# The last attention of a four-layer kernel: probabilities turned in 32x32 blocks on VectorE and moved by DMA, instead of transposed on TensorE

**Profiler page.** How to read it: one execution, slowest core, us unless ns; L and a number is a source line. 1 busy time by engine, 2 the same in 40 slices (tenths; PEclk the granted TensorE clock), 3 DMA queues, 4 the chain that set the end, 5 groups by cost and what they waited for, 6 DMA issues and landing times. The chain is left out here.

```text
span 3218.2 us, 35697 instructions
## 1 busy us (share of the span) xinstructions
PE 2664.0 (83%) x12928; PEld 1429.9 (44%) x12928; DVE 1837.3 (57%) x4295; ACT 1180.3 (37%) x2279; POOL 424.0 (13%) x366
## 2 busy tenths in 40 slices
PE   6885772484787689799989979999969998988996
PEld 2332322132454444555554545554445555454554
DVE  5673652114777564367667257658436776725664
ACT  1432330121323143155544135535225554414552
POOL 1004315441000032000023000004100002300000
PEclk8997885686696889899999999999989999999998
DMA  7310004576110200200010100010020001010000
GB/s 235 103 28 15 14 14 145 188 246 231 55 57 7 99 1 1 79 1 1 1 53 8 66 15 1 1 41 13 7 80 1 1 1 53 7 66 1 1 1 7
DMA packets 64833, 156.39 MB, mean 49 GB/s; under 512 B 20838, under 2 KB 40934, under 8 KB 58634
## 3 DMA queue, kind: packets, MB, share of 16 engines
q1 hardware_dynamic: 56346, 143.14, 13.2%
q0 software_dynamic: 7168, 8.50, 0.9%
q10 hardware_dynamic: 1136, 2.37, 0.2%
HBM read 119.81 MB, written 29.74 MB: 46 GB/s over the span
## 5 line engine op out<-in xcount | busy, mean ns | idle before, releaser
L558 ACT ACTIVATE pbuf<-ps,least 128x512 f32<-128x512 f32 (+1 forms) x512 | 456.4, 902 | 308.9 <-DVE least L498 218.5
L567 ACT ACTIVATE work<-ps 128x512 f32<-128x512 f32 x640 | 352.6, 602 | 488.6 <-PE ps L450 488.5
L450 PEld LDWEIGHTS ps<-consts,pbuf 128*128 128x128 f32 x3072 | 339.9, 142 | 266.3 <-issue 240.6
L450 PE MATMUL ps<-consts,pbuf 128*128 128x128 f32 x3072 | 420.8, 279 | 44.2 <-DVE work L522 25.9
L434 PE MATMUL ps<-kH,qT 64*128 64x512 f32 x1536 | 397.4, 637 | 47.0 <-ACT pbuf L558 41.5
L500 DVE CUSTOM_DVE_ANT_0 ps<-ps,mask 128x1024 f32<-128x1024 f32 x256 | 309.0, 1248 | 218.4 <-PE ps L434 218.0
L587 POOL TENSOR_SCALAR pbuf<-pbuf,recip 128x512 f32<-128x512 f32 x128 | 200.1, 1574 | 1564.2 <-DVE recip L508 1564.2
L463 PE MATMUL ps<-work,vh 128*64 128x512 f32 x1536 | 357.4, 609 | 6.1 <-issue 5.3
L514 DVE TENSOR_SCALAR pbuf<-pbuf,recip 128x1024 f32<-128x1024 f32 (+1 forms) x384 | 249.3, 663 | 11.3
L434 PEld LDWEIGHTS ps<-kH,qT 64*128 64x128 f32 x1536 | 136.1, 191 | 199.5 <-issue 129.8
L1228 ACT ACTIVATE early<-ps 128x1536 f32<-128x1536 f32 x86 | 123.9, 1440 | 249.3 <-PE ps L1061 190.7
(11 more groups left out here) (329 smaller groups left out, 3301.3 us busy)
## 6 DMA issues: line engine op xcount, KB each, us to landing
early<-in_L_wgu SPq DMA_DIRECT2D x24, 768.0 KB
expert_rows<-zero_rows SPq DMA_DIRECT2D x16, 1024.0 KB, 11.4
yg<-expert_rows SPq DMA_DIRECT2D x16, 1024.0 KB, 5.9
early<-in_L_wd SPq DMA_DIRECT2D x24, 384.0 KB
arena<-in_L_wo SPq DMA_DIRECT2D x8, 1024.0 KB, 10.3
arena<-in_L_wff SPq DMA_DIRECT2D x4, 2048.0 KB, 9.4
more<-in_L_wgu SPq DMA_DIRECT2D x8, 768.0 KB
xb<-x_scratch SPq DMA_DIRECT2D x8, 512.0 KB, 7.1
```

Of the source, the lines that this page charges most:

```text
L450: last = nc.tensor.transpose(ps[:, 4 + j, c * P:(c + 1) * P], probs[n % np_][:, kc * P:(kc + 1) * P], ident)
L558: nc.scalar.activation(probs[n % np_], scores(n), ACT.Exp, bias=least[:, n % 8:n % 8 + 1], scale=-1.0, accum_out=sums[:, n % 8:n % 8 + 1]) ...
L567: nc.scalar.activation(turned_to(p, half, j), turned_from(j), ACT.Copy).then_inc(kept[half], 1)
```

**Starting point.**

| | before |
|---|---|
| time, median of 3 runs (lowest to highest) | 3222.14 us (3217.72 to 3222.67) |
| the profiled execution's own time | 3219.94 us |
| its span in the profile | 3218.2 us |
| TensorE, matmuls | 2664.0 us busy, 83% of the span |
| VectorE | 1837.3 us, 57% |
| ScalarE | 1180.3 us, 37% |
| GpSimd | 424.0 us, 13% |
| mean granted TensorE clock | 0.903 of 2.4 GHz |
| last attention, third batch element (2401 to 2656 us): TensorE, VectorE, ScalarE, GpSimd busy | 243.45, 178.06, 137.28, 0.00 us of 255 us |

**Computes.**

```python
    def _L3_xattn_ref(x, latents, mask, g1, b1, g2, b2, Wq, Wkv, Wout):
        import jax, jax.numpy as jnp
        import numpy as np
        EPS = 1e-05
        def layer_norm(x, g, b):
            mu = jnp.mean(x, axis=-1, keepdims=True)
            var = jnp.mean((x - mu) ** 2, axis=-1, keepdims=True)
            return (x - mu) * jax.lax.rsqrt(var + EPS) * g + b
        heads, dim_head = (16, 64)
        b, n, D = x.shape
        l = latents.shape[1]
        xn = layer_norm(x, g1, b1)
        ln_lat = layer_norm(latents, g2, b2)
        q = ln_lat @ Wq
        kv = jnp.concatenate([xn, ln_lat], axis=1) @ Wkv
        k, v = jnp.split(kv, 2, axis=-1)
        def to_heads(t):
            return t.reshape(t.shape[0], t.shape[1], heads, dim_head).transpose(0, 2, 1, 3)
        q, k, v = (to_heads(q), to_heads(k), to_heads(v))
        scale = 1.0 / np.sqrt(np.sqrt(dim_head)).astype(np.float32)
        weight = jnp.einsum('bhld,bhnd->bhln', q * scale, k * scale)
        full_mask = jnp.concatenate([mask, jnp.ones((b, l), dtype=bool)], axis=1)
        neg = -jnp.finfo(weight.dtype).max
        weight = jnp.where(full_mask[:, None, None, :], weight, neg)
        weight = jax.nn.softmax(weight.astype(jnp.float32), axis=-1).astype(q.dtype)
        out = jnp.einsum('bhln,bhnd->bhld', weight, v)
        out = out.transpose(0, 2, 1, 3).reshape(b, l, heads * dim_head)
        return out @ Wout
...
    x = x + jnp.tanh(g_xattn[3]) * _L3_xattn_ref(ctx_1024, _layernorm(x, axis=-1), mask_BxS2_bk0, L3_xattn_g1, L3_xattn_b1, L3_xattn_g2, L3_xattn_b2, L3_xattn_Wq, L3_xattn_Wkv, L3_xattn_Wout)
```

**Modification.** The probabilities of a pair are kept in a buffer of 4 strips of 32 partitions, and their columns are ordered so that VectorE's transpose of 32 x 32 blocks turns them in place in one instruction per pair (128 x 2048). Sixteen DMAs per pair (64 KB each) then bring each 32-row strip to the partitions where TensorE wants it, 12 issued by SyncE and 4 by ScalarE. The keys and the mask are stored in the order that this needs. The division of the first head's tile goes to GpSimd, that of the second to ScalarE. The score tiles use three double banks in turn instead of two; the value products are made per half group (256 columns), two pairs behind. ScalarE copies the projected values and the attention's output out of PSUM, VectorE the projected queries and keys. All groups but the last of the output projection are made ahead of the last value products.

```diff
@@ -587,6 +587,243 @@
                 nc.gpsimd.tensor_scalar(x, x, recip[:, n % 8:n % 8 + 1], None, mult).then_inc(probs_ready[1], 1)
     return tensor, vector, scalar, av_kept, jobs_kept, plan, divider
+def attention_moved(nc, sem, name, ps, groups, q_of, k_of, v_of, mask, probs, pts, sums, recip, least, out,
+                    jobs, slots, score_jobs):
+    per = 2 * NT
+    N = groups * NT
+    strips = P // 32
+    arrivals = strips * strips * 16
+    scores_ready = sem(name + "_scores_ready")
+    least_ready = sem(name + "_least_ready")
+    exp_ready = sem(name + "_exp_ready")
+    recip_ready = sem(name + "_recip_ready")
+    pool_divided = sem(name + "_pool_divided")
+    act_divided = sem(name + "_act_divided")
+    turned = sem(name + "_turned")
+    moved = [sem(name + f"_moved_{i}") for i in range(4)]
+    av_ready = sem(name + "_av_ready")
+    av_kept = sem(name + "_av_kept")
+    jobs_ready = {w: sem(name + "_jobs_ready_" + w) for w in "va"}
+    jobs_kept = {w: sem(name + "_jobs_kept_" + w) for w in "va"}
+    def where(n):
+        g, r = divmod(n, per)
+        return g, r // 2, r % 2
+    def scores(n):
+        b = n % 3 * 2
+        return ps[:, b:b + 2, :].rearrange("p b k -> p (b k)")
+    def unit(n):
+        return probs[n // 2 % 4][:, :, n % 2, :]
+    def keeper(job):
+        return job[2] if len(job) > 2 else "v"
+    def plan(background):
+        before, need, need_values = {}, [{}], [{}]
+        count = {"v": 0, "a": 0}
+        for n in range(groups * per):
+            g, i = divmod(n, per)
+            own = [job for job, slot in zip(jobs(g + 1), slots) if slot == i] if g + 1 < groups else []
+            before[n] = own + background.get(n, [])
+            for job in own:
+                count[keeper(job)] += job[0] is not None
+            if own:
+                done = sum(slot <= i for slot in slots)
+                if done >= score_jobs and len(need) < g + 2:
+                    need.append(dict(count))
+                if done == len(slots):
+                    need_values.append(dict(count))
+            for job in background.get(n, []):
+                count[keeper(job)] += job[0] is not None
+        return before, need, need_values, count
+    def tensor(pe, background={}):
+        before, need, need_values, _ = plan(background)
+        done = {"v": 0, "a": 0}
+        last_kind = [None]
+        def all_kept(counts):
+            for w, n in counts.items():
+                if n:
+                    pe.wait_ge(jobs_kept[w], n)
+        def project(job):
+            if job[0] is None:
+                return
+            if last_kind[0]:
+                pe.wait_ge(jobs_kept[last_kind[0]], done[last_kind[0]])
+            w = keeper(job)
+            job[0](pe).then_inc(jobs_ready[w], 1)
+            done[w] += 1
+            last_kind[0] = w
+        def score(p):
+            if p % NT == 0:
+                all_kept(need[p // NT])
+            if p:
+                pe.wait_ge(exp_ready, 2 * p - 1)
+            for kb in range(2):
+                for n in (2 * p, 2 * p + 1):
+                    g, qt, s = where(n)
+                    last = nc.tensor.matmul(scores(n)[:, kb * BANK:(kb + 1) * BANK], q_of(g, s, qt), k_of(g, s, kb),
+                                            start=True, stop=True)
+                    if kb == 1:
+                        last.then_inc(scores_ready, 1)
+        def values(h):
+            g, half = divmod(h, 2)
+            for p in (2 * h, 2 * h + 1):
+                pe.wait_ge(moved[p % 4], arrivals * (p // 4 + 1))
+            if half == 0:
+                all_kept(need_values[g])
+            if h:
+                pe.wait_ge(av_kept, h)
+            for c in range(2 * NT):
+                for s in range(2):
+                    last = nc.tensor.matmul(ps[64 * s:64 * (s + 1), 6, half * 256:(half + 1) * 256], v_of(g, s, c),
+                                            pts[:, 2 * half:2 * half + 2, :, s, c, :].rearrange("p t a q -> p (t a) q"),
+                                            start=c == 0, stop=c == 2 * NT - 1)
+            last.then_inc(av_ready, 1)
+        score(0)
+        for p in range(N):
+            if p + 1 < N:
+                score(p + 1)
+            if p >= 4 and p % 2 == 0:
+                values(p // 2 - 2)
+            for n in (2 * p, 2 * p + 1):
+                for job in before[n]:
+                    project(job)
+        def rest():
+            values(N // 2 - 2)
+            values(N // 2 - 1)
+        return rest
+    def vector(v, background={}):
+        before = plan(background)[0]
+        done = [0]
+        def keep_jobs(n):
+            for job in before[n]:
+                if job[0] is None:
+                    job[1](v)
+                elif keeper(job) == "v":
+                    v.wait_ge(jobs_ready["v"], done[0] + 1)
+                    job[1](v).then_inc(jobs_kept["v"], 1)
+                    done[0] += 1
+        def find(n):
+            v.wait_ge(scores_ready, n + 1)
+            x = scores(n)
+            nc.vector.tensor_tensor_reduce(out=x, in0=x, in1=mask, scale=1.0, scalar=FMAX, op0=add,
+                                           op1=ALU.min, accum_out=least[:, n % 8:n % 8 + 1])\
+                .then_inc(least_ready, 1)
+        def invert(n):
+            v.wait_ge(exp_ready, n + 1)
+            at = slice(n % 8, n % 8 + 1)
+            nc.vector.reciprocal(recip[:, at], sums[:, at]).then_inc(recip_ready, 1)
+        def turn(p):
+            v.wait_ge(pool_divided, p + 1)
+            v.wait_ge(act_divided, p + 1)
+            x = probs[p % 4].rearrange("p j s r -> p (j s r)")
+            nc.vector.transpose(x, x).then_inc(turned, 1)
+        find(0)
+        find(1)
+        invert(0)
+        invert(1)
+        for p in range(N):
+            if p + 1 < N:
+                find(2 * p + 2)
+                find(2 * p + 3)
+                invert(2 * p + 2)
+            turn(p)
+            if p + 1 < N:
+                invert(2 * p + 3)
+            keep_jobs(2 * p)
+            keep_jobs(2 * p + 1)
+    def move(eng, p, diagonal):
+        eng.wait_ge(turned, p + 1)
+        if p >= 4:
+            eng.wait_ge(av_ready, p // 2 - 1)
+        for a in range(strips):
+            for j in range(strips):
+                if (a == j) == diagonal:
+                    eng.dma_start(pts[32 * j:32 * (j + 1), p % NT, a, :, :, :].rearrange("p s c q -> p (s c q)"),
+                                  probs[p % 4][32 * a:32 * (a + 1), j, :, :].rearrange("p s r -> p (s r)"))\
+                        .then_inc(moved[p % 4], 16)
+    def scalar(act, background={}):
+        before = plan(background)[0]
+        done = [0]
+        def exponent(n):
+            p = n // 2
+            act.wait_ge(least_ready, n + 1)
+            if p >= 4 and n % 2 == 0:
+                act.wait_ge(moved[p % 4], arrivals * (p // 4))
+            nc.scalar.activation(unit(n), scores(n).rearrange("p (j r) -> p j r", j=strips), ACT.Exp,
+                                 bias=least[:, n % 8:n % 8 + 1], scale=-1.0,
+                                 accum_out=sums[:, n % 8:n % 8 + 1]).then_inc(exp_ready, 1)
+        def divide(n):
+            act.wait_ge(recip_ready, n + 1)
+            nc.scalar.activation(unit(n), unit(n), ACT.Copy, scale=recip[:, n % 8:n % 8 + 1]).then_inc(act_divided, 1)
+        def keep_values(h):
+            g, half = divmod(h, 2)
+            act.wait_ge(av_ready, h + 1)
+            at = slice(half * 256, (half + 1) * 256)
+            nc.scalar.activation(out[:, g, at], ps[:, 6, at], ACT.Copy).then_inc(av_kept, 1)
+        exponent(0)
+        exponent(1)
+        divide(1)
+        for p in range(N):
+            if p + 1 < N:
+                exponent(2 * p + 2)
+                exponent(2 * p + 3)
+            if p >= 5 and p % 2:
+                keep_values((p - 5) // 2)
+            for n in (2 * p, 2 * p + 1):
+                for job in before[n]:
+                    if job[0] is not None and keeper(job) == "a":
+                        act.wait_ge(jobs_ready["a"], done[0] + 1)
+                        job[1](act).then_inc(jobs_kept["a"], 1)
+                        done[0] += 1
+            if p + 1 < N:
+                divide(2 * p + 3)
+            move(act, p, True)
+        keep_values(N // 2 - 2)
+        keep_values(N // 2 - 1)
+    def divider(pool):
+        for p in range(N):
+            pool.wait_ge(recip_ready, 2 * p + 1)
+            n = 2 * p
+            nc.gpsimd.tensor_scalar(unit(n), unit(n), recip[:, n % 8:n % 8 + 1], None, mult).then_inc(pool_divided, 1)
+    def mover(sp):
+        for p in range(N):
+            move(sp, p, False)
+    return tensor, vector, scalar, divider, mover, av_kept, exp_ready, jobs_kept, plan
 def turn_job(nc, ps, ident, src, c, ready, keep_it):
@@ -2319,7 +2556,7 @@
         vh = [keep(f"vh_{i}", [P, KEYS3 // P, P]) for i in range(2)]
         work = keep("work", [P, 2 * 8 * S])
```

(59 more changed lines are left out.)

**Forecast.** The order of work between VectorE and TensorE was taken to bound the kernel: 3222 + 28 x 0.1 for groups + 56 for clock + 25 for background and stage ends = about 3305 us; predicted 3300, between 3160 and 3420.

**After the run.** Run time went up by 3.3%.

The changed kernel takes 3329.35 us (median of 10 runs, 3315.08 to 3336.6) against 3219.93 us (10 runs, 3209.4 to 3238.87): ratio 1.0328, 95% interval 1.0305 to 1.0351, so about 109 us slower. The profiled execution took 3328.99 us, with a span of 3327.3 us.

The account below looks back on a forecast made before the run.

Parts of the forecast that it names:

- projections that wait behind the turn: Two pairs per group, two projections through one PSUM bank: copy, product, scores and hand-offs follow VectorE's turn in series, 10.6 us.
- The turn: VectorE's transpose of 2048 columns per pair in the last attention: bounded by 1.5 and 2.5 us, taken as 2.2 us.
- Pairs without paired projections: Other two pairs of each group in the last attention: two minima, the turn and three hand-offs, 5.6 us each.
- The clock: TensorE idles some 5 us before a copy; a slower product and score add 3 us, in two thirds of 28 groups 56 us.
- Background work and stage ends: Longer chain at each stage's end of the last attention and paired background projections: an estimated 25 us added.
- Moves and GpSimd hidden: In the last attention's loop, DMA and GpSimd should stay hidden, having two or more pairs of slack.
- the transposes taken off TensorE: Last attention: two batches of 1.09 us per pair leave TensorE, about 269 us over 128 pairs, if nothing replaced them.

**Why the prediction was right.**

The forecast was 3300 us (its sum gave 3305), slower, by this chain: TensorE's transposes go, but each group of four pairs stays at 32.4 us because VectorE's turn of the 32 x 32 blocks and the projections come in series, and idle TensorE then runs at a lower clock. The kernel took 3329.35 us, slower by 3.3%. The direction and the deciding step came out as forecast; the sizes of several terms did not, and some of these misses cancelled. Step by step:

- **Main cause: projections that wait behind the turn.** Two pairs of a group have two projections each, which share one PSUM bank. These pairs were to take 10.6 us, since the first projection is copied out of PSUM only after the turn, the second is made only after that copy, and the next scores only after the second. They took 12.3 and 10.3 us in one group of the fourth stage (means of seven groups 11.6 and 10.5). This step decides the outcome: with the first copy merely moved ahead of the turn the kernel took 3209.76 us, and with the projections spread over the pairs 3188.61 us, both with the same moves and the same divisions, against 3329.35 us as changed and 3219.93 us before. The order of copy and turn alone thus accounts for the whole loss of 109 us.
- **Right for one of the two pairs.** Where the queries are copied behind the turn, TensorE waits 5.78 us before it makes the first keys. The pair with the second keys and the first values follows another path, which the forecast did not have: TensorE makes the value products (3.67 us) ahead of those keys, and the keys end some 0.5 us after the turn. With the copy ahead of the turn this pair still took 10.3 us. That the forecast of 10.6 us came near it is luck.
- **The turn.** Priced at 2.2 us between bounds of 1.5 and 2.5; it took 2.31 us for 128 x 2048.
- **Pairs without paired projections.** Put at 5.6 us for two minima, the turn and three hand-offs of 0.3; they took 6.5. The term left out was ScalarE's own issuing: four moves hold it some 2.5 us per pair, and the exponent behind them starts late (its tile's minimum had been read out at 3083.76 us, the exponent began at 3085.38, right behind the issues). Without those four moves such pairs took 4.9 to 5.2 us and the kernel 3266.04 us, 63 us less. So the issuing cost 1.3 to 1.6 us a pair, and the rest of the pair had been put 0.4 to 0.7 us too high.
- **The clock.** TensorE was to idle some 5 us before a second projection and then lose 3 us, in two thirds of the groups: 2 us a group. In the seven groups of the fourth stage it idled 4.0 to 5.8 us before the first keys; the keys took 3.4 to 3.8 us instead of 1.98 each time, the scores behind them 2.3 to 2.9 us instead of 1.99 in three groups, which also makes 2.0 us a group. The granted clock of the third stage went from 0.99 to 0.90. The Trainium skill, page "TensorE: Matmul & The Clock Gate", section "What's actually happening", says that the array is throttled by default and activity releases it; the slow matmuls right after the idle time agree.
- **Background work and stage ends.** Put at 25 us together. The three stages with background work for the next batch element lost 29 to 30 us, the one without 15.3, so this work cost about 3 x 14.6 = 44 us. Some 23 us of it lie in the last group of a stage, where its transposes wait for copies behind the turn, the rest in the groups before, where VectorE normalises. With the first copy of a pair ahead of the turn these three stages took 243.7 to 245.4 us and the one without 240.6, so most of this cost goes with the same order of work. Against it stands a gain that the forecast did not have: the last group of the fourth stage, without projections, took 20.4 us instead of 24.4. The same gain, taken for all four stages, makes 16 us. What lies outside the loops lost 4 us. Together that is 32 us.
- **Moves and GpSimd hidden.** No engine's wait for a moved block appears inside the loop of the changed kernel, and GpSimd's division (2.85 us) waits for the reciprocal. That held. The data were hidden, their issuing on ScalarE was not.

The sum by what was measured: the groups with projections 4 x 19.3 = 77 us (35.1 us a group instead of 32.3; the forecast had 59 us for them), and the 32 us for background work and ends (forecast 25), together 109 us. The forecast also put the transposes taken off TensorE at 269 us; two of 1.09 us in each of 128 pairs make 279, and no other term used the figure. They came off an engine that now waits: TensorE was busy 238.24 of 249.60 us in the third stage before and 202.55 of 279.80 us after.

**What to carry to other kernels.**

When work moves from the busiest engine to a neighbour, walk the loop once in program order of both engines: a copy that stood in a gap can end up behind the new long instruction, and through a single PSUM buffer it then holds the engine that was relieved. Before judging the move, put short hand-off copies ahead of long instructions (here worth 120 us) or spread the products that need them over the steps (here 141 us). Price issuing a DMA as work of the issuing engine: four issues per pair on ScalarE were worth 63 us. Expect that idle time on TensorE can be paid again in clock: the keys after 4.0 to 5.8 us of waiting took up to 3.78 us instead of 1.98.

**What was new of the hardware.**

- Issuing one 64 KB move of 32 rows held SyncE's queue for 591 ns and ScalarE's for 616 ns (medians; 507 and 513 at least), and the data landed 2.0 us after issue. The Trainium skill, page "DMA: Bandwidth & Descriptors", section "Anatomy of one DMA — SWDGE (gpsimd) path", gives for that other path about 2 us of fixed cost, which the landing resembles, and some 50 ns for the sequencer's dispatch. These moves went from SyncE and ScalarE, so no run here shows that path's dispatch.
- VectorE's turn of 2048 columns took 2311 ns, less than twice the masked minimum of 1024 columns (1245 ns).
- Work saved in one place came back as clock: with the projections spread over the pairs and ScalarE's moves left out, some pairs fell from 6.5 to 5.5 us, and the second values, after a wait of 2.58 us, took 3.48 us; with the projections spread and all moves kept they took 2.05 us in the group read, after a wait of 2.57 us. So the wait just before does not by itself tell which of the two levels follows.
